# Attention over a graph: where the rows' table is stored from, and when the next rows and masks are loaded

## What was changed

The two stores of the rows' table go from SyncE's program to ScalarE's, one step after the square root. In batches 1 and later the statistics and the table are made two steps earlier (LN_AT 6 to 4), the load of the next unturned x moves from the value tiles to the last four query and key steps, in quarters of 512 KB, and the load of the table stands behind the first step instead of ahead of it. In batch 0 the quarters of x(2) come at j = 4 to 7, the statistics and the table of x(2) at j = 6 and 7, x(3) in quarters among the value tiles; three of the eight masks and two adjacency loads move into the value tiles, and the low halves of the next turned batch come four tiles later.

```diff
@@ -171,8 +171,12 @@
         LN_SMALL = 7
         LN_OPS = 2 * T + LN_SMALL
         FIRST = [range(0, T // 2), range(T // 2, T)]
-        LN_AT = 6
+        LN_AT = 4
         LN1_AT = 2
+        X_QUARTERS = 4
+        MASK_BESIDE = {0: 0, 1: 1, 3: 2, 4: 3, 7: 4}
+        MASK_BESIDE_V = {1: 5, 4: 6, 7: 7}
+        ADJ_BESIDE = {2: 2, 3: 3, 6: 4, 7: 5}
         H_OPS = 2 * C
 
         block = ctx.enter_context(nc.Block())
@@ -202,8 +206,10 @@
             load_adj(0)
             load_adj(1)
 
-            def load_x(b):
-                sp.dma_start(xs[:, :, :], x[b].rearrange("(t p) n -> p t n", p=P)).then_inc(x_loaded, 16)
+            def load_x(b, n):
+
+                ts = slice(n * T // X_QUARTERS, (n + 1) * T // X_QUARTERS)
+                sp.dma_start(xs[:, ts, :], x[b, ts.start * P:ts.stop * P].rearrange("(t p) n -> p t n", p=P)).then_inc(x_loaded, 16)
 
             def load_turned(b):
 
@@ -212,13 +218,6 @@
                 else:
                     sp.wait_ge(hT_lo_made, b * T + T)
                 sp.dma_start(xT[:, :, :], x_turned[b + 1].rearrange("(c p) n -> p c n", p=P)).then_inc(xT_loaded, 16)
-
-            def store_rows(b):
-
-                sp.wait_ge(ln_steps, (b - 1) * LN_OPS + LN_OPS)
-                with nc.allow_non_contiguous_dma(reason="two vectors of 1024"):
-                    sp.dma_start(stat_d[b, 0].rearrange("(t p) -> p t", p=P), mv[:, :, 0]).then_inc(stat_stored, 16)
-                    sp.dma_start(stat_d[b, 1].rearrange("(t p) -> p t", p=P), rstd[:, :]).then_inc(stat_stored, 16)
 
             def load_rows(b):
                 sp.wait_ge(stat_stored, b * 32 + 32)
@@ -234,34 +233,36 @@
                         load_qk(sp, sh, qk_d, early, 0, 0, n)
                 if left:
                     load_turned(b)
-                    if not masks_beside(b):
+                for j in range(J):
+                    if left and not masks_beside(b) and j == 1:
                         load_rows(b)
-                for j in range(J):
-                    if masks_beside(b) and j == LN1_AT:
+                    if masks_beside(b) and LN1_AT <= j < LN1_AT + X_QUARTERS:
                         sp.wait_ge(ln_steps, T)
-                        load_x(2)
-                    if masks_beside(b) and j == LN1_AT + 1:
-                        store_rows(1)
-                    if masks_beside(b) and j == LN1_AT + 3:
+                        load_x(2, j - LN1_AT)
+                    if masks_beside(b) and j == LN1_AT + 4:
                         load_rows(0)
-                    if left >= 2 and j == LN_AT + 1:
-                        store_rows(b + 2)
+                    if left >= 3 and not masks_beside(b) and j >= J - X_QUARTERS:
+                        sp.wait_ge(ln_steps, (b + 1) * LN_OPS + T)
+                        load_x(b + 3, j - (J - X_QUARTERS))
                     sp.wait_ge(qk_hi_made, b * J + (j + 1))
                     sp.dma_start(qk_d[b, j // 2, 2 * (j % 2)], hi_out[:, j % 2, :].bitcast(F32)).then_inc(qk_stored[j % 2], 16)
                     sp.wait_ge(qk_lo_made, b * J + (j + 1))
                     sp.dma_start(qk_d[b, j // 2, 2 * (j % 2) + 1], lo_out[:, j % 2, :].bitcast(F32)).then_inc(qk_stored[j % 2], 16)
-                    if masks_beside(b) and j + 2 < T:
-                        load_adj(j + 2)
+                    if masks_beside(b) and j in ADJ_BESIDE:
+                        load_adj(ADJ_BESIDE[j])
                 for i in range(V_PARTS):
                     sp.wait_ge(v_made, b * T + (i + 1) * VT)
                     sp.dma_start(v_d[b, :, :, i * VT * P:(i + 1) * VT * P].rearrange("a p n -> p a n"),
                                  v_out[:, i % 2].rearrange("p a t n -> p a (t n)")).then_inc(v_stored[i % 2], 16)
-                    if left >= 3 and i == 0:
-                        sp.wait_ge(ln_steps, (b + 1) * LN_OPS + T)
-                        load_x(b + 3)
+                    if masks_beside(b) and i < 2:
+                        load_adj(T - 2 + i)
+                    if masks_beside(b):
+                        sp.wait_ge(ln_steps, LN_OPS + T)
+                        load_x(3, i)
 
             sp.wait_ge(h_turned, T)
-            load_x(1)
+            for n in range(X_QUARTERS):
+                load_x(1, n)
             batches(sp, B, step)
             for i in range(2):
                 sp.wait_ge(qk_stored[i], 32 * (J // 2) * B)
@@ -304,6 +305,13 @@
                 act.wait_ge(ln_steps, (b - 1) * LN_OPS + 2 * T + 2)
                 nc.scalar.activation(y0[:, :], rv[:, :], ACT.Sqrt).then_inc(sqrt_made, 1)
 
+            def store_rows(b):
+
+                act.wait_ge(ln_steps, (b - 1) * LN_OPS + LN_OPS)
+                with nc.allow_non_contiguous_dma(reason="two vectors of 1024"):
+                    act.dma_start(stat_d[b, 0].rearrange("(t p) -> p t", p=P), mv[:, :, 0]).then_inc(stat_stored, 16)
+                    act.dma_start(stat_d[b, 1].rearrange("(t p) -> p t", p=P), rstd[:, :]).then_inc(stat_stored, 16)
+
             def sqrt_first(h):
                 ts = slice(FIRST[h][0], FIRST[h][-1] + 1)
                 act.wait_ge(ln0_steps, h * (T + LN_SMALL) + T + 2)
@@ -338,10 +346,19 @@
                     after(act, qk_stored[j % 2], b * (32 * (J // 2)) + 32 * (j // 2))
                     nc.scalar.activation(hi_out[:, j % 2, :], qk_ps[:, j % 2, :], ACT.Identity,
                                          bias=bqk[:, j // 2, j % 2:j % 2 + 1]).then_inc(qk_hi_made, 1)
-                    if masks_beside(b) and j == LN1_AT:
-                        sqrt(1)
-                    if left >= 2 and j == LN_AT:
-                        sqrt(b + 2)
+                    if masks_beside(b):
+                        if j == LN1_AT:
+                            sqrt(1)
+                        if j == LN1_AT + 1:
+                            store_rows(1)
+                        if j == J - 1:
+                            sqrt(2)
+                            store_rows(2)
+                    elif left >= 2:
+                        if j == LN_AT:
+                            sqrt(b + 2)
+                        if j == LN_AT + 1:
+                            store_rows(b + 2)
                 if left:
                     for t in range(T):
                         next_hi(b, t)
@@ -370,7 +387,7 @@
                                                    op0=ALU.mult, op1=ALU.subtract).then_inc(w_lo_made, 1)
 
             def row_stats(b, tiles):
-                dve.wait_ge(x_loaded, b * 16)
+                dve.wait_ge(x_loaded, b * (16 * X_QUARTERS))
                 for t in tiles:
                     nc.vector.bn_stats(stats[:, t, :], xs[:, t, :]).then_inc(ln_steps, 1)
 
@@ -438,15 +455,21 @@
                                                    in1=hi_out[:, j % 2, :].bitcast(F32), op0=ALU.add,
                                                    op1=ALU.subtract).then_inc(qk_lo_made, 1)
                     if masks_beside(b):
-                        make_masks(j)
-                    if masks_beside(b) and j < LN1_AT:
-                        row_stats(1, FIRST[j])
-                    if masks_beside(b) and j == LN1_AT:
-                        layer_norm(1)
-                    if left >= 2 and j in (LN_AT - 2, LN_AT - 1):
-                        row_stats(b + 2, FIRST[j - LN_AT + 2])
-                    if left >= 2 and j == LN_AT:
-                        layer_norm(b + 2)
+                        if j in MASK_BESIDE:
+                            make_masks(MASK_BESIDE[j])
+                        if j < LN1_AT:
+                            row_stats(1, FIRST[j])
+                        if j == LN1_AT:
+                            layer_norm(1)
+                        if j >= J - 2:
+                            row_stats(2, FIRST[j - J + 2])
+                        if j == J - 1:
+                            layer_norm(2)
+                    elif left >= 2:
+                        if j in (LN_AT - 2, LN_AT - 1):
+                            row_stats(b + 2, FIRST[j - LN_AT + 2])
+                        if j == LN_AT:
+                            layer_norm(b + 2)
 
                 for t in range(T):
                     part = t // VT
@@ -456,7 +479,14 @@
                     nc.vector.tensor_tensor(v_out[:, part % 2, :, t % VT, :], v_ps[:, t % 2, :].rearrange("p (a n) -> p a n", a=PAIRS),
                                             bv_bc[:, :].rearrange("p (a n) -> p a n", a=PAIRS),
                                             ALU.add).then_inc(v_made, 1)
-                    if left:
+                    if masks_beside(b) and t in MASK_BESIDE_V:
+                        make_masks(MASK_BESIDE_V[t])
+                    if left and not masks_beside(b):
+                        next_lo(b, t)
+                    elif left and t >= T // 2:
+                        next_lo(b, t - T // 2)
+                if masks_beside(b):
+                    for t in range(T // 2, T):
                         next_lo(b, t)
 
```

## What the kernel has to compute

```python
h = jnp.maximum(_layernorm(x, axis=-1), 0.0)          # x: 16 x 1024 x 512
q = (h @ Wq + bq).reshape(b, n, H, HD)                # H = 8, HD = 64; k and v alike
scores = einsum('bqhd,bkhd->bhqk', q, k) / sqrt(HD) + (1.0 - adj) * -1e9
out = einsum('bhqk,bkhd->bqhd', softmax(scores), v).reshape(b, n, d)
return x + out @ Wo + bo
```

## The kernel as it stood

| what | value |
|---|---|
| median of 3 runs | 3788.42 us (3783.43 to 3790.06) |
| profiled execution | 3789.67 us, its span 3787.6 us |
| TensorE (PE) busy | 3708.6 us, 98% of the span |
| VectorE, ScalarE, GpSimd busy | 2542.6, 2097.7, 1613.4 us |
| DMA over 165 to 230 us (one batch) | share 0.78, 242 GB/s; PE busy 63.57 of 65 us |
| DMA over 20 to 100 us (batch 0) | share 0.85, 243 GB/s; PE busy 62.48 of 80 us |
| table's two stores, issue to landing | 10.5 and 12.5 us (median), 4 KB each |
| 2 MB load of xs, issue to landing | 14.5 us (median) |

### One profiled run, no edit

The page is one execution under the profiler, slowest core; times in us unless marked ns, Lnnn a source line. Parts: engine busy times, 40 slices in busy tenths (PEclk is TensorE's granted clock), DMA queues, the critical chain, the costliest instruction groups (busy, mean ns, idle before and its releaser), DMA issues.

```text
span 3787.6 us, 85249 instructions
## 1 busy us (share of the span) xinstructions
PE 3708.6 (98%) x32800; PEld 2556.2 (67%) x32800; DVE 2542.6 (67%) x5124; ACT 2097.7 (55%) x3487; POOL 1613.4 (43%) x1398
## 2 busy tenths in 40 slices
PE   6999999999999999999999999999999999999998
PEld 5788887878875666666666666666666666666665
DVE  5434343443337777777777777777777777777775
ACT  2122222222227777767677776777767777677674
POOL 0332232423204444544544445445454454544444
PEclk9999999999999999999999999999999999999999
DMA  8877878787655555555555555555555555555553
GB/s 272 224 253 215 261 214 246 240 225 251 194 184 140 150 153 158 153 158 150 155 157 152 159 151 154 155 153 160 150 156 154 152 161 149 157 154 152 160 149 97
DMA packets 338465, 665.19 MB, mean 176 GB/s; under 512 B 61120, under 2 KB 93888, under 8 KB 338112
## 3 DMA queue, kind: packets, MB, share of 16 engines
q1 hardware_dynamic: 338112, 660.32, 61.3%
HBM read 458.76 MB, written 201.45 MB: 174 GB/s over the span
## 4 chain that ended last, share of the span: by engine, by line
PE 69%; DVE 0%; DMA 0%; SPq 0%; issue 0%; ACT 0%; DVEq 0%
PE o_ps L844 25%; PE s_ps L815 19%; PE t_ps L829 15%; PE y_ps L856 10%; DMA k_hl<-qk_scratch 0%; DVE pT L762 0%; SPq L78 0%; DVE xy L775 0%; DVE oT_lo L769 0%; DVE probs L751 0%; SPq L82 0%; SPq L633 0%; ACT oT_hi L724 0%; SPq L630 0%; DVE low L751 0%
## 5 line engine op out<-in xcount | busy, mean ns | idle before, releaser
L683 POOL TENSOR_SCALAR probs<-probs,recip 128x1024 f32<-128x1024 f32 x1024 | 1148.1, 1121 | 1429.9 <-DVE recip L757 1429.9
L751 DVE CUSTOM_DVE_ANT_0 probs<-s_ps,mask 128x1024 f32<-128x1024 f32 x1024 | 1246.7, 1217 | 60.0 <-PE s_ps L815 59.2
L709 ACT ACTIVATE probs<-probs,low 128x1024 f32<-128x1024 f32 x1024 | 1182.0, 1154 | 97.7 <-DVE low L751 97.7
L715 ACT COPY pT<-t_ps 128x512 f32<-128x512 f32 x1024 | 600.6, 587 | 665.5 <-PE t_ps L829 655.4
L762 DVE COPY pT<-t_ps 128x512 f32<-128x512 f32 x1024 | 698.0, 682 | 396.9 <-PE t_ps L829 381.3
L844 PE MATMUL o_ps<-pT,v_sb 128*64 128x512 f32 x4096 | 963.1, 602 | 0.9 <-DVE pT L762 0.9
L829 PEld LDWEIGHTS t_ps<-ident,probs 64*128 64x128 f32 x16384 | 638.1, 139 | 429.5 <-issue 364.8
L829 PE MATMUL t_ps<-ident,probs 64*128 64x64 f32 x16384 | 705.8, 225 | 10.5 <-DVE pT L762 10.4
L815 PE MATMUL s_ps<-k_hl,q_hh 64*128 64x512 f32 x4096 | 687.7, 411 | 8.0 <-PEq L98 4.2
L844 PEld LDWEIGHTS o_ps<-pT,v_sb 128*64 128x64 f32 x4096 | 260.4, 136 | 393.3 <-issue 367.6
L284 POOL TENSOR_TENSOR xT<-xT,row_bc 128x512 f32<-128x512 f32 x120 | 152.5, 1304 | 710.5 <-DMA row_bc<-stat_scratch 710.5
(11 more groups left out here) (64 smaller groups left out, 4018.6 us busy)
## 6 DMA issues: line engine op xcount, KB each, us to landing
k_hl<-qk_scratch SPq DMA_DIRECT2D x512, 256.0 KB, 4.3
qk_scratch<-hi_out SPq DMA_DIRECT2D x128, 512.0 KB, 2.6
qk_scratch<-lo_out SPq DMA_DIRECT2D x128, 512.0 KB, 2.6
q_hh<-qk_scratch SPq DMA_DIRECT2D x256, 256.0 KB, 4.0
q_ll<-qk_scratch SPq DMA_DIRECT2D x256, 256.0 KB, 4.3
v_sb<-v_scratch SPq DMA_DIRECT2D x128, 512.0 KB, 5.2
v_scratch<-v_out SPq DMA_DIRECT2D x64, 512.0 KB, 6.0
xy<-in_x SPq DMA_DIRECT2D x128, 256.0 KB, 2.7
```

Of the source, the lines that this page charges most:

```text
L683: nc.gpsimd.tensor_scalar(probs[:, j, :], probs[:, j, :], recip[:, j:j + 1], 1.0, ALU.mult, ALU.mult).then_inc(normed, 1)
L709: nc.scalar.activation(probs[:, j, :], probs[:, j, :], ACT.Exp, bias=low[:, j:j + 1], scale=-1.0, accum_out=total[:, j:j + 1]).then_inc(ex ...
L715: nc.scalar.copy(pT[:, slot, hd, :, (2 * qt + 1) * HD:(2 * qt + 2) * HD], t_ps[1][:, :].rearrange("p (t n) -> p t n", t=T)).then_inc(kept[ ...
L751: nc.vector.tensor_tensor_reduce(probs[:, j, :], s_ps[k % 2][:, :], mask[:, qt, :], 1.0, 3.0e38, ALU.add, ALU.min, low[:, j:j + 1]).then_i ...
```

## Forecast, written ahead of the run

The prediction took TensorE to bound the kernel, so only its first-stage idling could be won back: 12 us at value tiles plus 7 us in batch 0, less 5 us lost there, 14 us less, 3774 us (3761 to 3790).

## Measured

Slower: a run takes 2.3% more time than it did.

The changed kernel takes 3876.35 us (median of 8 runs, 3864.86 to 3880.57) against 3789.65 us for the kernel before on the same chip (8 runs, 3783.43 to 3793.06). The ratio is 1.0227, with a 95% interval of 1.0215 to 1.0239, or 86.7 us. The profiled execution has a span of 3876.4 us, 88.8 us more than before.

The account below looks back on a forecast made before the run.

Parts of the forecast that it names:

- the change takes the table's store out of this queue: SyncE's queue: without the table's store (5.18 us of issue in batch 0), most of TensorE's waits there were expected to go.
- the 15.9 us: First stage: TensorE's waits for value tiles to leave PSUM, put down to SyncE's queue; about 12 us expected to go.
- The term of 7 us: Batch 0: TensorE's 7.2 us wait for the low part of a query or key tile was expected to go.
- The loss in batch 0: Batch 0: two statistics halves of 2.46 us and the table ahead of the first value tiles cost TensorE 5 us.
- The other side: Quarters fill the queue, tile stores come late: 1.5 us in 13 batches, 10 in batch 0; 3806 us; slower: 0.10.

## Review

### Why the prediction was wrong

The forecast was 3774 us, 3761 to 3790, with a chance of 0.71 for faster; the kernel took 3876.35 us against 3789.65, 2.27% more (interval 2.15 to 2.39%).

**The main cause.** The table of the rows is stored as 2,048 packets of 4 bytes in each batch. Behind that store, in a batch of the loop looked at closely, all DMA traffic of the core falls to between 13 and 61 GB/s for about 12 us. The change made the table two steps earlier, so that this falls at step 5 of the queries and keys, where step 7 needs the buffer of step 5's store; there ScalarE was idle 11.29 us, where 4.2 to 4.4 us are usual, and TensorE waited 4.9 us on average in each of 13 batches (63.4 us, before 14.1 us with all its waits), with products at the 1.2 GHz level behind each wait. Making the table two steps earlier in the kernel before, with nothing else changed, cost 55.6 us and gave nearly the same waits, 62.8 us. Writing the changed kernel's table as 32-byte pieces took the loop's waits to none and the time to 37.0 us below the kernel before. (Each run of another kernel is compared with the kernel before on its own chip. The kernels with 32-byte pieces leave out the order of the rows and the mean, and tell of time alone.) By the traces, 14.8 of the 88.8 us between the spans are lost before batch 1 starts. The loop behind it is 75.9 us longer, 49.3 us by more waiting and 26.7 us by slower products (TensorE is busy for 1013.1 us of it in place of 986.4), and what follows is 1.9 us shorter.

**The step that failed: "the change takes the table's store out of this queue".** The prediction priced the store as an obstacle in SyncE's queue, from its 5.18 us of issue and its place ahead of the tile stores, and took it for gone once another engine issued it. What it cost lay in its packets and came along to ScalarE's queue: the changed kernel's two stores took 11.4 and 11.9 us to land (median), from SyncE's queue in the kernel before 10.5 and 12.5 us. With the store back on SyncE's queue at the same steps the kernel was still 90.1 us slower than the kernel before. The Trainium skill (DMA: Bandwidth & Descriptors, "Issuing engines are not separate DMA queues") says that transfers started by different engines run on the same 16 DMA engines and interleave there. The landing times in these traces agree. The same page of the Trainium skill ("Rules for kernel authors") says that a last dimension that is not contiguous turns into one descriptor per element. The 26,879 packets that 32-byte pieces save agree with that.

**What was not priced at all: the two steps.** The prediction spoke of the quarters in the last four steps, and not of the table's store going from step 7 to step 5. The kernel before showed the collapse, 127, 33 and 30 GB/s from 828 to 840 us; it was looked for neither there nor in the 10.5 and 12.5 us that 4 KB took to land. At step 7 it fell on the value tiles, and there it cost up to two us of waiting a batch (11.7 us in 10 waits). The value tiles store 512 KB for every two tiles where the query and key steps store 1 MB in the same time; that this is why they bear it better is argued, not shown. With the table's store alone put back to step 7 the changed kernel was 18.7 us slower than the kernel before, in place of 86.7.

**The wait at the value tiles was put down to the wrong load.** The prediction blamed the 2 MB of x behind the first value store for the 15.9 us. With the table in 32-byte pieces and x left where it was, the kernel before had no such wait in its loop and was 17.4 us faster. The gain was there to be had, but by the packets. The rest of the change adds nothing to it: with 32-byte pieces the loop takes 980.5 us in the changed kernel and 979.4 us in the kernel before, TensorE busy throughout in both, and batch 1 starts at 114.20 and 107.89 us (two chips).

**The term of 7 us came true.** The wait of 7.2 us in batch 0 for the low part of a key tile went; all waits of that kind fell from 8.8 to 1.0 us (60 to 1,700 us). With the table's stores back in SyncE's program one of 5.5 us returned, so freeing that program does help here. But with 32-byte pieces in SyncE's program, where the kernel before has its stores, these waits were 2.2 us: here too the packets cost the time, and the queue only passed it on.

**The loss in batch 0 was seen, in part for a wrong reason, and too small.** The estimate was 5 us for statistics and a table ahead of the first value tiles. The wait at value tile 2 came out at 22.3 us, and batch 1 started 14.8 us later than before. The prediction, and the description of the change ahead of it, put the quarters of x(2) in batch 0 at steps 4 to 7; the code has them at 2 to 5. What VectorE waited for was not the last quarter but an adjacency load behind SyncE's wait for the table. The half of the statistics and the table that then stood ahead of the first value tile took 9.9 us, and with the table in 32-byte pieces a wait of 10.2 us was left: this term was real, and mis-sized by half. On ScalarE's queue, beside a full SyncE queue, the slowest table store took 27.2 us to land (15.0 us with the stores back on SyncE's queue, where the wait was 10.4 us).

**The other side was named, with another cause.** The sentence on late tile stores in each batch had the place right. It blamed the quarters, and allowed 1.5 us a batch where 4.9 us and a slow clock came.

### What to carry to other kernels

Before a small transfer is moved, look at the throughput of all DMA traffic in the 10 to 15 us behind it, not at its bytes or its queue: a store of many tiny packets costs whatever waits for a DMA at that moment, so either it is written in longer pieces or it is put where nothing tight stands behind it. (No kernel that keeps the order of the rows was run here with longer pieces.) Moving it to another engine's queue freed the first engine's program here, and nothing of the DMA engines. Where DMA empties a double buffer, look at what a stall longer than the buffer's slack costs twice: here 49.3 us in TensorE's waiting and 26.7 us in slower products behind the waits.

### What was not expected of the hardware

The page's table of queues hides the cost. It gives ScalarE's queue, with all the table's stores, 0.4% of the engines' time:

```profile
q10 hardware_dynamic: 31200, 0.12, 0.4%
```

Yet 30,720 of those packets (15 tables of 2,048) hold other traffic down for some 12 us in each batch of the loop. The mean busy share does not show it either: it read 1.76 in the 4 us that moved 48 GB/s. GB/s against time does, and so do the 11 to 12 us that 4 KB took to land.

The length of a wait does not tell by itself what it costs in clock. Behind each of the 13 waits in the changed kernel's loop, 3.71 to 6.43 us long, the granted clock was 0.50 to 0.64 over the next 4 us. Among shorter waits both were seen. In the kernel before it stayed at 1.00 behind one of 1.73 us at 110.98 us, and was 0.60 behind one of 1.88 us at 778.72 us. In the changed kernel it was 1.00 behind one of 2.78 us at 123.64 us, and 0.59 behind one of 1.98 us at 131.36 us.
